# Products with zeros in the gaps of TensorE between the stages of a four-layer perceiver kernel

### What is the reference?

```python
x = x + _L0_xattn_ref(_layernorm(x), mask, ctx_2048, ctx_2048, wq, wk, wv, wo)
x = x + _L0_attn_ref(_layernorm(x), ...)
x = x + _L0_ffn_ref(_layernorm(x), ...)
x = x + _L1_xattn_ref(_layernorm(x), ctx_2048, mask)
x = x + _L1_attn_ref(_layernorm(x), ...)      # norms once more inside, with a gain and a shift
x = x + _L1_ffn_ref(_layernorm(x), ...)
x = x + _L2_xattn_ref(_layernorm(x), ctx_2048, ...)
x = x + _L2_attn_ref(_layernorm(x), ...)
x = x + _L2_ffn_ref(_layernorm(x), ...)
x = x + _L3_xattn_ref(_layernorm(x), ctx_2048, ...)
x = x + _L3_attn_ref(_layernorm(x), ...)
x = x + _L3_ffn_ref(_layernorm(x), ...)       # norms once more inside, twice
```

### Which lines change?

`keep_busy(core, bank, n)` issues `n` products of a 128 by 128 block of zeros with 256 columns of zeros, each with start and stop set, into the named bank. It waits for nothing. `norm` issues six of them (or the number its caller gives) ahead of the wait for the normed rows, into bank 7, and one behind the transposes, into bank 0; the first norm of the kernel issues none. The other calls stand ahead of, or behind, the transposes named in the diff. Nothing else is changed.

```diff
--- before.py
+++ after.py
@@ -227,7 +227,7 @@
 
 
 def norm(core, ready, src, dst, dstT, eps, rms=False, gain=None, shift=None, operands=None, scale=1.0,
-         square=None):
+         square=None, busy=6):
 
 
     nc, ps, c = core.nc, core.psum, core
@@ -274,10 +274,12 @@
 
     @c.on(nc.tensor)
     def _(pe):
+        keep_busy(core, ps[7], busy)
         pe.wait_ge(*c.at("normed", 1))
         for i in range(DC):
             last = nc.tensor.transpose(ps[7][:, i * P:(i + 1) * P], dst[:, i * P:(i + 1) * P], core.ident)
         last.then_inc(*c.up("normed_turned"))
+        keep_busy(core, ps[0], 1 if busy else 0)
 
     @c.on(nc.scalar)
     def _(act):
@@ -288,7 +290,13 @@
     return c.at("norm_copied", 1)
 
 
-def turn(core, ready, rows, cols, n, scale=1.0):
+def keep_busy(core, bank, n):
+
+    for _ in range(n):
+        core.nc.tensor.matmul(bank[:, 0:2 * P], core.zeros[:, 0:P], core.zeros[:, :], start=True, stop=True)
+
+
+def turn(core, ready, rows, cols, n, scale=1.0, busy=(0, 0)):
 
 
     nc, ps, c = core.nc, core.psum, core
@@ -297,12 +305,14 @@
 
     @c.on(nc.tensor)
     def _(pe):
+        keep_busy(core, ps[7], busy[0])
         for b in range(banks):
             after(pe, ready[b])
             for i in range(4 * b, min(4 * b + 4, n)):
                 last = nc.tensor.transpose(ps[4 + b][:, (i % 4) * P:(i % 4 + 1) * P], rows[:, i * P:(i + 1) * P],
                                            core.ident)
             last.then_inc(*c.up("bank_turned"))
+        keep_busy(core, ps[7], busy[1])
 
     @c.on(nc.scalar)
     def _(act):
@@ -561,7 +571,7 @@
     return c.at("products_ready", 1)
 
 
-def turn_and_down(core, ready, rows, hT, units, scale=1.0, evacuate=None, meanwhile=None):
+def turn_and_down(core, ready, rows, hT, units, scale=1.0, evacuate=None, meanwhile=None, busy=0):
 
 
     nc, ps, c = core.nc, core.psum, core
@@ -592,6 +602,7 @@
                                         stop=(k == N * DC - 1))
             units[j].done(last)
 
+        keep_busy(core, ps[0], busy)
         for b in range(3):
             turn_bank(b)
         down(0)
@@ -1140,7 +1151,7 @@
 
     with core.scratch(qT=[P, DC, P], kT=[P, DC, P], v=[P, D]) as (qT, kT, v):
         with core.scratch(xn=[P, D], xnT=[P, DC, P]) as (xn, xnT):
-            turned = norm(core, core.x_ready, core.x, xn[:, :], xnT[:, :, :], 1e-5)
+            turned = norm(core, core.x_ready, core.x, xn[:, :], xnT[:, :, :], 1e-5, busy=0)
             cols_split = split()
             made = project_cols(core, turned, xnT, ring.take("L0_xattn_wq"), fours(qT), scale=D ** -0.5)
             made += project_cols(core, None, xnT, ring.take("L0_xattn_wk"), fours(kT), first=1)
@@ -1154,7 +1165,7 @@
             attn_landed = core.load("l0_attn_landed", passed, [(small[:, :], core.dram["L0_attn_small"])])
             ffn_landed = core.load("l0_ffn_landed", None, [
                 (router[:, :], core.dram["L0_ffn_small"]), (bias[:, :], core.dram["L0_ffn_rows"].partition_broadcast(P))])
-            turned = turn(core, [passed], o, qT, DC)
+            turned = turn(core, [passed], o, qT, DC, busy=(3, 2))
             core.x_ready = project_down(core, turned, qT, ring.take("L0_xattn_wo"), add_to_x(core), stored)
             cleared = core.clear_stage(core.x_ready)
             split = split_first_columns(core, parts, core.x_ready)
@@ -1367,7 +1378,7 @@
             (ffn[:, 896:960], core.dram["L1_ffn_rows"].partition_broadcast(P))])
         normed = norm(core, core.x_ready, core.x, xn[:, :], None, 1e-5)
         turned = norm(core, normed, xn[:, :], xg[:, :], xgT[:, :, :], 1e-5, gain=gain[:, 0:D], shift=gain[:, D:2 * D],
-                      operands=gain_landed)
+                      operands=gain_landed, busy=34)
         units = ring.take("L1_attn_W_in")
         keys, values, queries = (kvq[:, j * D:(j + 1) * D] for j in range(3))
         c.begin()
@@ -1434,7 +1445,7 @@
             V.scalar_tensor_tensor(out=y[:, :], in0=ps[3][:, :], scalar=1.0, in1=queries, op0=ALU.add,
                                    op1=ALU.mult).then_inc(*c.up("gated"))
 
-        turned = turn(core, [c.at("gated", 1)], y, xgT, DC, scale=0.5)
+        turned = turn(core, [c.at("gated", 1)], y, xgT, DC, scale=0.5, busy=(1, 1))
         core.x_ready = project_down(core, turned, xgT, ring.take("L1_attn_W_out"), add_to_x(core))
         l1_ffn(core, ffn, ffn_landed)
 
@@ -1814,8 +1825,10 @@
                     project(j)
                 turn_queries(0)
                 project(3)
+                keep_busy(core, ps[7], 6)
                 for j in range(1, 4):
                     turn_queries(j)
+                keep_busy(core, ps[0], 3)
 
             @c.on(nc.scalar)
             def _(act):
@@ -1912,7 +1925,7 @@
 
             gated = [c.at("gated", j + 1) for j in range(4)]
             core.x_ready = turn_and_down(core, gated, acc[:, :, :].rearrange("p h d -> p (h d)"), outT,
-                                         ring.take("L2_xattn_Wo"))
+                                         ring.take("L2_xattn_Wo"), busy=5)
     return landed
 
 
@@ -2039,6 +2052,7 @@
                     last = nc.tensor.matmul(ps[j][:, :], xnT[:, i, :], u.data[:, i, :], start=(i == 0),
                                             stop=(i == DC - 1))
                 u.done(last)
+            keep_busy(core, ps[7], 9)
             turn_bank(0)
             turn_bank(1)
             transform(0)
@@ -2301,12 +2315,14 @@
                     last = nc.tensor.matmul(ps[0][:, :], xnT[:, i, :], unit.data[:, i, :], start=(i == 0),
                                             stop=(i == DC - 1))
                 unit.done(last)
+                keep_busy(core, ps[7], 13)
                 for b in range(4):
                     pe.wait_ge(*c.at("repeated", b // 2 + 1))
                     for i in range(4 * b, 4 * b + 4):
                         last = nc.tensor.transpose(ps[4 + b][:, (i % 4) * P:(i % 4 + 1) * P],
                                                    repeated[:, i * P:(i + 1) * P], core.ident)
                     last.then_inc(*c.up("bank_turned"))
+                keep_busy(core, ps[0], 7)
 
             @c.on(nc.gpsimd)
             def _(pool):
@@ -2406,7 +2422,7 @@
         ffn_landed = core.load("l3_ffn_landed", None, [(rows[:, :], core.dram["L3_ffn_rows"].partition_broadcast(P))])
         with core.scratch(xn=[P, D], xnT=[P, DC, P], qT=[P, HEADS, P], kT=[P, HEADS, P], v=[P, F],
                           oT=[P, HEADS, P]) as (xn, xnT, qT, kT, v, oT):
-            turned = norm(core, core.x_ready, core.x, xn[:, :], xnT[:, :, :], 1e-5)
+            turned = norm(core, core.x_ready, core.x, xn[:, :], xnT[:, :, :], 1e-5, busy=8)
             c.begin()
 
             @c.on(nc.scalar)
@@ -2462,7 +2478,7 @@
     ):
         normed = norm(core, core.x_ready, core.x, xn[:, :], None, 1e-5)
         turned = norm(core, normed, xn[:, :], h[:, :], hT[:, :, :], 1e-6, rms=True, gain=ln1, operands=landed,
-                      square=square)
+                      square=square, busy=14)
         units = ring.take("L3_ffn_wv") + ring.take("L3_ffn_wk") + ring.take("L3_ffn_wq")
         to = [t[:, i * D:(i + 1) * D] for t, n in ((v, 2), (k, 2), (q, 4)) for i in range(n)]
         bias = [t[:, i * D:(i + 1) * D] for t, n in ((bv, 2), (bk, 2), (bq, 4)) for i in range(n)]
@@ -2567,7 +2583,7 @@
                                                           bank))
         added = project_down(core, out, oT, ring.take("L3_ffn_wo"), lambda bank, link: V.tensor_tensor(
             x1[:, :], xn[:, :], bank, ALU.add))
-        turned = norm(core, added, x1[:, :], h[:, :], hT[:, :, :], 1e-6, rms=True, gain=ln2, square=square)
+        turned = norm(core, added, x1[:, :], h[:, :], hT[:, :, :], 1e-6, rms=True, gain=ln2, square=square, busy=9)
         c.begin()
 
         @c.on(nc.vector)
```

### What did one profiled run look like?

One profiled execution on the slowest core, in us unless ns is written; L12 is line 12 of the kernel. 1 busy time (PEld: TensorE's weight loads), 2 busy tenths in 40 slices (PEclk: granted clock), 3 DMA queues, 4 the chain that ended last, 5 costly groups with the idle time before them and its releaser, 6 DMA issues.

```text
span 3167.8 us, 57611 instructions
## 1 busy us (share of the span) xinstructions
PE 3020.5 (95%) x20185; PEld 2428.2 (77%) x20185; DVE 2151.6 (68%) x3536; ACT 1750.5 (55%) x3133; POOL 936.8 (30%) x378
## 2 busy tenths in 40 slices
PE   7999999998899999999689999999997799999988
PEld 6888888887588888888468888888884388888744
DVE  5677677673488888888568888888883355555251
ACT  4445455442344444444157777777772199999422
POOL 4778787780133333343111111111110000000000
PEclk9999999999899999999899999999998899999999
DMA  7555555555666666665564444444432677778653
GB/s 278 179 198 194 182 205 183 186 179 182 223 193 189 189 201 184 187 200 170 158 179 116 111 114 98 115 111 110 105 79 106 203 182 187 188 188 187 203 186 136
DMA packets 471321, 535.53 MB, mean 169 GB/s; under 512 B 227552, under 2 KB 329952, under 8 KB 458272
## 3 DMA queue, kind: packets, MB, share of 16 engines
q1 hardware_dynamic: 471200, 533.99, 56.5%
HBM read 377.88 MB, written 156.01 MB: 169 GB/s over the span
## 4 chain that ended last, share of the span: by engine, by line
PE 93%; DVE 3%; ACT 2%; DMA 1%; issue 1%; POOL 0%; SPq 0%; DVEq 0%; ACTq 0%
PE banks L92 20%; PE banks L94 20%; PE banks L93 20%; PE banks L2187 7%; PE banks L2201 6%; PE banks L1576 6%; PE banks L341 2%; PE banks L378 2%; PE banks L420 2%; PE banks L591 1%; PE banks L2485 1%; PE banks L1598 1%; PE banks L862 1%; PE banks L1801 1%; ACT scores L517 0%
## 5 line engine op out<-in xcount | busy, mean ns | idle before, releaser
L894 POOL TENSOR_TENSOR rnorm<-sumsq,minus_half 128x32 f32<-128x32 f32 (+1 forms) x196 | 670.0, 3429 | 178.9 <-DVE sumsq L951 168.6
L92 PE MATMUL banks<-w,col_parts 128*128 128x512 f32 x1568 | 612.7, 391 | 0.0
L94 PE MATMUL banks<-w,col_parts 128*128 128x512 f32 x1568 | 610.7, 390 | 0.0
L93 PE MATMUL banks<-w,col_parts 128*128 128x512 f32 x1568 | 610.4, 389 | 0.0
L2258 ACT ACTIVATE probs<-banks 128x1024 f32<-128x1024 f32 x392 | 400.3, 1026 | 22.8 <-PE banks L2187 3.0
L2237 DVE CAST keysT<-turned 64x2048 fp32r<-64x2048 f32 x196 | 239.3, 1221 | 176.6 <-PE banks L2201 173.5
L94 PEld LDWEIGHTS banks<-w,col_parts 128*128 128x128 f32 x1568 | 294.3, 188 | 61.6
L93 PEld LDWEIGHTS banks<-w,col_parts 128*128 128x128 f32 x1568 | 294.4, 188 | 59.9
L92 PEld LDWEIGHTS banks<-w,col_parts 128*128 128x128 f32 x1568 | 294.4, 188 | 59.9
L1631 DVE CUSTOM_DVE_ANT_0 probs<-banks,mask 128x896 f32<-128x896 f32 x224 | 244.1, 1090 | 120.5 <-PE banks L94 111.6
L1694 POOL TENSOR_TENSOR value_parts<-values,value_parts 128x896 fp32r<-128x896 f32 x56 | 118.6, 2118 | 652.6 <-ACT value_parts L1725 652.6
(11 more groups left out here) (403 smaller groups left out, 5558.5 us busy)
## 6 DMA issues: line engine op xcount, KB each, us to landing
weight_ring<-in_weights SPq DMA_DIRECT2D x98, 1024.0 KB, 4.8
rows<-in_ctx_rows SPq DMA_DIRECT2D x196, 256.0 KB, 3.2
narrow_keys<-turned SPq DMA_DIRECT2D x98, 512.0 KB, 2.9
grouped_keys<-turned SPq DMA_DIRECT2D x392, 128.0 KB, 2.1
keysT<-grouped_keys SPq DMA_DIRECT2D x56, 896.0 KB, 6.5
turned<-narrow_keys SPq DMA_DIRECT2D x196, 256.0 KB, 4.0
raw_cols<-in_ctxT_chunks SPq DMA_DIRECT2D x194, 256.0 KB, 3.3
narrow_values<-values SPq DMA_DIRECT2D x98, 272.0 KB, 2.1
```

The lines of the kernel that those rows point to most:

```text
L92: nc.tensor.matmul(out, short(sh), short(mh), start=start, stop=False)
L93: nc.tensor.matmul(out, short(sh), short(ml), start=False, stop=False)
L94: return nc.tensor.matmul(out, short(sl), short(mh), start=False, stop=stop)
L894: nc.gpsimd.tensor_tensor(rnorm[p][:, :], sumsq[p][:, :], core.minus_half[:, 0:heads], ALU.pow).then_inc(c.sem("rnorm_ready"), 1)
```

### What were the times without the change?

| what | value |
|---|---|
| median of three runs | 3171.96 us |
| the profiled execution, its own time | 3169.11 us |
| its span in the trace | 3167.8 us |
| TensorE busy | 3020.5 us (95%) |
| VectorE busy | 2151.6 us (68%) |
| share of TensorE in the chain that ended last | 93% |
| mean granted TensorE clock | 0.976 of full speed |

### What was expected?

TensorE was taken to set the time (93% of the chain that ended last). 3172 us, less 28 us taken back behind waits, plus 2 us for overrunning zeros, gave 3146 us; 3136 to 3160 us with 8 chances in 10.

### Faster or slower?

The kernel now needs 0.95% less time.

| | before | after |
|---|---|---|
| median of six runs | 3170.28 us | 3139.84 us |
| lowest to highest | 3167.4 to 3173.38 us | 3138.67 to 3141.65 us |
| profiled execution, its own time | 3169.11 us | 3140.02 us |
| span in the trace | 3167.8 us | 3138.7 us |
| TensorE busy | 3020.5 us (95%) | 3061.0 us (98%) |

The ratio of after to before is 0.9905, with a 95% interval of 0.9893 to 0.9916: faster by 0.95%, 30.4 us between the medians. TensorE is busy for 40.5 us more in a span that is 29.1 us shorter; the other engines do what they did.

The account below looks back on a forecast made before the run.

Parts of the forecast that it names:

- The zeros remove none of the waiting; the gain lies behind it.: Between stages: TensorE's 38.5 us in ten waits and 15.7 us in one stay; the gain comes behind the waits.
- 10.4: Twelve products behind a short wait: 10.4 us due at full clock against 12.91 us; 2.9 us lost at that place.
- Some 38 us lost in all, a quarter of it kept: Whole kernel: near 38 us lost, all on the path; gaps left open should keep about a quarter.
- The four shares of that 38: Losses place by place: about 11 us, 9.5, 13 and 6 us, from layer 0 through layer 3.
- The 28 us that I took back: Whole kernel: 28 us regained of the near 38 us lost, since open gaps keep about a quarter.
- 11 us lost: Layers 0 and 1's sweep entry: about 11 us lost before the change.
- 9.5: Rest of layer 1: 9.5 us lost before the change.
- 13: Layer 2 and up to layer 3's sweep: 13 us lost before the change.
- The layer 3 surplus: Rest of layer 3, behind its sweep: the prediction had 6 us lost there.
- Two microseconds for the zeros that overrun their waits.: At the filled waits: six products about 2.8 us in 3.1, thirty-four about 16.1 in 15.7; 2 us charged.
- 0.4725 us: Each product of 256 zero columns: half of 0.945 us, since four took 3.78 us at half clock.
- The rival, that zeros would not hold the clock and would end late (3190 us): Long wait: clock falls 4 us in, zeros end some 12 us late; elsewhere about 1 us; 3190 us; slower given 0.05.

### Why was the prediction right, and which step missed?

- **Main cause.** TensorE's clock used to fall to half (1.2 GHz) when it waited between stages, and the work behind most of the waits ran at half clock at first. The zeros fill the waits, and the clock stays up. The mean granted clock rose from 0.976 to 0.995 and the median fell from 3170.28 to 3139.84 us; in the traces 24 stretches at half clock became 5, and TensorE's own products 35.6 us shorter. With the same places but one product in each, the clock was 0.977 and the time 3164.79 us; with half of the products 0.986 and 3157.57 us (the kernel before, beside these runs: 3168.77 us). The more of each wait is filled, the more is won, and a product at each stage alone wins little. The Trainium skill, page "TensorE: Matmul & The Clock Gate", Part 1, says that "the default state is throttled, and activity releases the throttle". The trace agrees, and shows that products whose operands are all zeros serve as such activity: through 14.9 us of them the clock stayed at 1.00.
- **"The zeros remove none of the waiting; the gain lies behind it."** Right at most places. At the wait ahead of layer 2's query projections the transposes start 3.12 us behind the stage before, as they did; then four transposes went from 1.11 to 0.66 us and twelve projections from 12.91 to 10.57 us, where I had put 10.4 for the latter. What I had not in the sum is that waits grow when TensorE gets faster: TensorE's own products became 35.6 us shorter, and 6.5 us of that went into longer waits, which leaves 29.1 us.
- **Some 38 us lost in all, a quarter of it kept.** The four shares of that 38 (11, 9.5, 13 and 6 us) add up to 39.5. The 28 us that I took back came close to the 29.1 us of the trace, but errors in both directions cancel in it, and that is luck. From the end of the first sweep to the start of the second I had 11 us lost. TensorE's own work there became some 6.4 us shorter; 0.87 us went into a longer wait ahead of layer 0's attention (3.99 for 3.13 us) and 0.52 us into longer waits just ahead of the second sweep, so 5.0 us came back. The wait for the memory mask, which got no zeros, is still there (2.3 us, and 1.9 more for the split queries), the clock falls in it, and the second sweep begins at half clock for longer than before, which costs the 0.5 us there. In the rest of layer 1, up to the norm ahead of layer 2, 6.1 us came of 9.5. In layer 2 and up to the last sweep it was 10.5 of 13: the faster projections of layer 2 now outrun VectorE, and TensorE waits 2.25 us for the first rescaled queries, where it had waited for nothing, so that of 2.8 us gained since the norm 0.55 us are left at that point. In the rest of layer 3 it was 8.0 where I had 6.
- **The layer 3 surplus** comes in part from places without zeros. Ahead of the last head attention TensorE waits 2.23 us in both traces. Before, the clock fell there (scores of 5.03 us); after, it did not (3.74 us). It went the other way in layer 2's head attention: there the clock fell to 0.50 in both, but the output product behind it took 4.58 us before and 5.45 us after. So an unfilled gap of 1.5 to 2.2 us loses the clock in one program and not in another. What decides it, no run here shows. The Trainium skill, same page, Part 1, says that one kernel shows a different number of slow products at its start from run to run. No run here tests that at a start; the run without the products behind the transposes does spread over 9 us (3142.35 to 3151.7).
- **"Two microseconds for the zeros that overrun their waits."** This step failed, in size: next to nothing overran. I had put a product at 0.4725 us, a quarter of the 3.78 us of four at half clock, halved. One product alone takes 0.60 us, six 2.75 and thirty-four 14.84: about 0.43 us each and 0.17 us once, and I had spread that once-only part over four. So 34 ended 0.99 us ahead of the rows they bridge, and six ended 0.34 to 2.0 us ahead. Only at the queries of layer 2 do six stand ahead of transposes that had not waited before. The transposes after them come 3.42 us behind the projections as they did, and the last ones 0.4 us later. Ahead of the last sweep, where seven products and the sweep's own four zero products follow each other, the sweep's four start 5.5 us behind the transposes with the seven and without them.
- **The rival, that zeros would not hold the clock and would end late (3190 us)**, needed the clock to fall about 4 us into the long wait. It stayed at 1.00 for all of it.
- **What one lost clock costs.** With the zeros of the 15.7 us wait and the one product behind its transposes taken out, the kernel took 3142.45 us, 2.6 us more than with them, a difference that the medians alone hardly show. The trace shows 0.45 us in the transposes and 1.80 us in the projections. A fifth of all the products (35 of 175) thus brings about a tenth of the gain. The price is one per fall, for the work done until the clock is back, and not one per microsecond waited: the wait of 15.65 us cost 2.25 us behind it, one of 3.12 us had cost 2.79 us.

### What carries over to other kernels?

Where a kernel is bound by TensorE in short stages, look at the granted clock behind each wait and at the same operation at both levels (here 1.11 us against 0.66 us): count the falls, and price each by the work done until the clock is back, some 1.6 to 2.8 us here. Look at the projections too, not only at the first operation: behind a wait of 4.29 us in the kernel before, the transposes took 0.66 us, and yet the thirty-two products after them took 29.13 us where they now take 27.73. Filling a wait that can't be removed is then worth that price, whatever its length, so many short waits are worth more than one long one. Size the filler by its duration at full clock and end it just short of the awaited rows; with half of the products, which left 1.8 us of a 3 us wait open, well under half of the gain came. After each speed-up the waits have to be read again, as new ones open in front of VectorE.

### What did the runs show of the hardware that was not expected?

- The clock can fall over gaps that look harmless. Without the product behind the transposes, 0.98 us idle, 0.66 us of transposes and 0.69 us idle ended in a fall, directly behind 14.8 us of dense products; with that product (0.25 us idle left of the 0.69) it stayed. That is one place in one execution of each kernel, and other norms kept the clock without that product.
- A gap's length alone doesn't tell whether the clock falls. At the queries of layer 2 it stayed over 2.25 us idle in the kernel after (four products in 3.60 us):

```profile
1586.43 0.66 PE L1819 MATMUL banks<-tables,q 128*128 128x128 f32 x4 [2.25 <-DVE q L1877]
1586.93 3.60 PE L1812 MATMUL banks<-weight_ring,xnT 128*128 128x512 f32 x8
```

At the same place it fell behind 1.96 us idle in the kernel without the zeros of the long wait (5.29 us):

```profile
1588.83 0.66 PE L1819 MATMUL banks<-tables,q 128*128 128x128 f32 x4 [1.96 <-DVE q L1877]
1589.33 5.29 PE L1812 MATMUL banks<-weight_ring,xnT 128*128 128x512 f32 x8
```

With half of the products a gap of 1.83 us kept the clock at one norm, while a gap of 1.47 us in a head softmax lost it in the kernel after. The row and the two windows of the kernel after are that place, in layer 2's head attention and the output product behind it, where the change put no zeros:

```profile
2421.99 1.11 PE L466 MATMUL banks<-tables,scores 128*128 128x128 f32 x4 [1.47 <-DVE scores L510]
...
2421.90:2428.60 6.70, 5.64 (x44) 2.95 (x44) 2.98 (x7) 4.78 (x20) 0.00 (x0) 0.50 0.00 0
2428.60:2432.20 3.60, 3.60 (x8) 1.51 (x5) 0.00 (x0) 0.27 (x1) 0.00 (x0) 0.50 0.00 0
```

They are the largest part of what is left of the half clock between the second sweep and the end.
